# LN2 of tile 0 between additions, tiles 7 to 10 normed in another order and turned by transfers, casts and slabs moved, last block of three tiles

### What does this kernel compute?

```python
def ffn(x, U, V, W1, b1, W2, b2):                 # D = 2048, 8 experts of rank 64
    h = relu(einsum('bsd,de->bse', x, W1) + b1)
    alpha = softmax(einsum('bse,ek->bsk', h, W2) + b2, axis=-1)
    vx = einsum('krd,bsd->bskr', V, x)
    uvx = einsum('kdr,bskr->bskd', U, vx)
    return einsum('bsk,bskd->bsd', alpha, uvx)

def attention(x, Wq, Wk, Wv, Wo):                 # 16 heads of 128
    q, k, v = (split_heads(x @ W) for W in (Wq, Wk, Wv))
    s = einsum('bhsd,bhtd->bhst', q, k) * 128 ** -0.5 + mask   # blocks of 64, |bi - bj| <= 2
    return merge_heads(einsum('bhst,bhtd->bhsd', softmax(s), v)) @ Wo

x = x + 0.5 * ffn(layernorm(x), U, V, W1, b1, W2, b2)
x = x + attention(layernorm(x), Wq, Wk, Wv, Wo)
x = x + 0.5 * ffn(layernorm(x), U, V, W1, b1, W2, b2)    # x: (4, 4096, 2048) float32
```

### Which lines change?

- LN2 of tile 0 is put between the additions of the first block, its norm on ACT, and x of tile 7 is loaded behind it. LN1 of tile 7 then stands ahead of LN2 of tiles 1 and 2; LN2 of tiles 3 and 4 and the norms and turns of tiles 7 to 10 have other places in the second block; tile 7 is turned by a transfer and no longer by PE, and tile 10 before V and no longer within it.
- The casts of W1 to DRAM: 4, 8 and 4 in the second, third and fourth block, where 8 and 8 stood in the third and fourth.
- At the start of the attention one half-row view of `Pn[0]` is cleared in place of three whole buffers, ahead of LN2 of tiles 14 and 15. LN2 of tile 16 and its turn move from the first to the second group of tiles.
- In the first pair of heads the slabs of the next pair are loaded from the third group on, one for each projection; Wo is cast from the second pair on.
- In the last layer the block of two tiles comes before the last block of three.

```diff
@@ -574,7 +574,7 @@
         if t not in norm_b:
             flush_ln()
         free = [first.v_done[place[t]]] if t in before else []
-        if t < 5 or t == 7:
+        if t < 5:
             xnT_tok[t] = norm.turn(*norm_b[t], xnTa, place[t], free)
         else:
             xnT_tok[t] = norm.turn_dma(S(f"tx{place[t]}"), *norm_b[t], xnTa, place[t], free)
@@ -590,6 +590,13 @@
             if then:
                 then()
         pending.append(apply)
+
+    def ln2_act(t, new):
+
+        st = norm.shift(*norm.stats(xa(t), x_add[t], minus=True))
+        ln2_b[t] = b, tok = norm.apply_act(xa(t), st)
+        x_free[t % 7] = (tok, x1_tok[t])
+        load_x(new, "gpsimd")
 
     def ln2_store(t):
         if t not in ln2_b:
@@ -653,7 +660,8 @@
                       (7, call(ln1_turn, 3)), (9, call(ln1_turn, 4)),
                       (36, call(ln1, 5)), (39, call(ln1, 6)), (41, flush_ln)])
     run_items(0, items, hooks)
-    vu_a(0, at_hooks([(("v", 1), call(ln1_turn, 5)), (("v", 2), call(ln1_turn, 6))]))
+    vu_a(0, at_hooks([(("v", 1), call(ln1_turn, 5)), (("v", 2), call(ln1_turn, 6)),
+                      (("u", 0), lambda: ln2_act(0, 7))]))
 
 
     copy_tok = {}
@@ -670,21 +678,21 @@
     def ln2_load(t, new):
         ln2(t, call(load_x, new, "gpsimd"))
 
-    for t in range(3):
-        ln2_load(t, 7 + t)
-    flush_ln()
+    ln1_half(7)
+    ln2_load(1, 8)
+    ln2_load(2, 9)
     items = [(s, e) for s in (0, 1) for e in range(16)]
     hooks = at_hooks([
-        (4, call(ln2_store, 0)), (7, call(ln2_store, 1)), (9, call(ln2_store, 2)),
-        (9, call(ln1_half, 7)), (10, call(ln2_load, 3, 10)), (10, flush_ln),
-        (11, call(ln1_act, 7)), (11, call(ln1_half, 8)), (13, call(ln1_turn, 7)),
-        (13, call(ln2_load, 4, 11)), (13, flush_ln), (17, call(ln1_act, 8)),
-        (18, call(ln2_store, 3)), (20, call(ln1_turn, 8)), (22, call(ln1_half, 9)),
-        (23, call(ln2_store, 4)), (26, call(ln1_act, 9)), (27, call(ln1_half, 10)),
-        (29, call(ln1_turn, 9)), (31, call(ln1_act, 10))]
-        + [(3 + 4 * i - i // 7, call(copy_vu, i)) for i in range(8)])
+        (1, call(ln2_store, 0)), (2, call(ln2_load, 3, 10)), (3, call(ln2_load, 4, 11)), (3, flush_ln),
+        (4, call(ln1_half, 8)), (5, call(ln1_act, 7)), (6, call(ln1_turn, 7)),
+        (7, call(ln2_store, 1)), (9, call(ln2_store, 2)), (9, call(ln1_half, 9)),
+        (11, call(ln2_store, 3)), (13, call(ln2_store, 4)), (15, call(ln1_half, 10)),
+        (18, call(ln1_act, 8)), (20, call(ln1_turn, 8)), (22, call(ln1_act, 9)),
+        (24, call(ln1_turn, 9)), (27, call(ln1_act, 10)), (29, call(ln1_turn, 10))]
+        + [(3 + 4 * i - i // 7, call(copy_vu, i)) for i in range(8)]
+        + [(5 + 8 * i, call(copy_w1, i)) for i in range(4)])
     run_items(1, items, hooks)
-    vu_a(1, at_hooks([(("v", 1), call(ln1_turn, 10))]))
+    vu_a(1, {})
 
 
     slab_tok = {}
@@ -789,8 +797,10 @@
             pairs.append(((5, 7, 9)[i], call(ln1, t)))
             pairs.append((9 + 2 * i, call(ln1_turn, t)))
         pairs.append((5 if last_blk else 10, flush_ln))
-        if blk in (2, 3):
-            pairs += [(2 * i + 1, call(copy_w1, 8 * (blk - 2) + i)) for i in range(8)]
+        if blk == 2:
+            pairs += [(2 * i + 1, call(copy_w1, 4 + i)) for i in range(8)]
+        if blk == 3:
+            pairs += [(2 * i, call(copy_w1, 12 + i)) for i in range(4)]
 
         if blk == len(BLOCKS) - 2:
             pairs += [(8 + i, lambda i=i: slab_part("k", 10, i, e=8 + i)) for i in range(8)]
@@ -810,9 +820,6 @@
 
 
     p.stage("attention")
-    ln2(14)
-    ln2(15)
-    flush_ln()
     events = {}
     slot = [0]
     S_ended = [[tbank["ended"][1 - tbank["at"]]], [banks5.ended[4], first.plg_ended]]
@@ -826,8 +833,11 @@
 
     p.wait("vector", copy_tok["vu"])
     p.wait("scalar", copy_tok["vu"])
-    for b in range(3):
-        p.op("vector", lambda e, b=b: e.memset(Pn[b][:, :], 0.0))
+
+    p.op("vector", lambda e: e.memset(view(Pn[0], 0, (384, 2), (1, 128)), 0.0))
+    ln2(14)
+    ln2(15)
+    flush_ln()
     units = [0]
     last_unit = {}
 
@@ -979,23 +989,26 @@
             for n, (kind, k) in enumerate(work):
                 if (kind, pr, g) != ("k", 0, 0):
                     proj(kind, pr, g, k)
-                if pr < PAIRS - 1 and g > 0 and n % 2 == 0:
-
-                    for q in range(2 if n == 0 else 1):
-                        if parts_due:
-                            load_slab(*parts_due.popleft(), proj_done[(pr, g)])
-                if pr < PAIRS - 1 and g == 0 and n < 5 and wo_casts:
+
+
+                if pr == 0 and g > 1:
+                    due = int(n < 6)
+                else:
+                    due = 0 if pr in (0, PAIRS - 1) or g == 0 or n % 2 else 2 if n == 0 else 1
+                for q in range(due):
+                    if parts_due:
+                        load_slab(*parts_due.popleft(), proj_done[(pr, g)])
+                if 0 < pr < PAIRS - 1 and g == 0 and n < 6 and wo_casts:
                     cast_wo(*wo_casts.popleft(), proj_done[(pr, g)])
                 if pr == PAIRS - 1 and parts_due:
                     load_wo(*parts_due.popleft(), proj_done[(pr, g)])
-                if pr == 0 and g == 0:
-                    if n == 3:
+                if (pr, g) == (0, 0) and n in (3, 5):
+                    turn_xn2({3: 14, 5: 15}[n], last_v)
+                if (pr, g) == (0, 1) and n in (2, 5):
+                    if n == 2:
                         ln2(16)
                         flush_ln()
-                        turn_xn2(14, last_v)
-                    if n == 5:
-                        turn_xn2(15, last_v)
-                    if n == 6:
+                    else:
                         turn_xn2(16, last_v)
                 between()
             next_units(pr, g, slot[0])
@@ -1076,7 +1089,7 @@
     norm_c = Norm(Pool(xnc))
     tbank["ended"] = [S_ended[0][0]] * 2
     norm_c_b, xnTc_tok = {}, {}
-    ORDER = [3, 4, 5, 0, 2, 1]
+    ORDER = [3, 4, 5, 0, 1, 2]
     place_c = {}
     for i, g in enumerate(ORDER):
         for k in range(QGROUPS[g][1]):
```

### What did one profiled run look like?

How to read it: one execution, slowest core, us unless ns; L and a number is a source line. 1 busy time by engine, 2 the same in 40 slices (tenths; PEclk the granted TensorE clock), 3 DMA queues, 4 the chain that set the end, 5 groups by cost and what they waited for, 6 DMA issues and landing times.

```text
span 1796.6 us, 34598 instructions; the slowest of 8 cores (1774.4 to 1796.6 us)
## 1 busy us (share of the span) xinstructions
PE 1726.2 (96%) x12544; PEld 1140.8 (64%) x12544; DVE 786.1 (44%) x1631; ACT 404.8 (23%) x998; POOL 222.4 (12%) x373
## 2 busy tenths in 40 slices
PE   3999899899799999999999999999999999999998
PEld 3876655455577777777777777775444455575555
DVE  5036475344455454545454555545213333153421
ACT  2311311111133333333333333332000011111111
POOL 2001121121111111111111111121000110011000
PEclk9999899999899999999999999999999999999999
DMA  9947877989957574757565556678681553264321
GB/s 210 180 91 229 209 251 176 201 156 182 106 83 103 74 107 76 105 80 94 83 93 94 81 84 81 117 175 254 213 315 49 144 161 127 57 182 129 104 78 55
DMA packets 288583, 242.07 MB, mean 135 GB/s; under 512 B 219808, under 2 KB 260768, under 8 KB 277536
## 3 DMA queue, kind: packets, MB, share of 16 engines
q1 hardware_dynamic: 238096, 121.27, 31.2%
q0 software_dynamic: 44848, 100.19, 29.0%
q10 hardware_dynamic: 5472, 18.40, 3.2%
HBM read 164.74 MB, written 77.07 MB: 135 GB/s over the span
## 4 chain that ended last, share of the span: by engine, by line
PE 85%; DMA 6%; DVE 4%; SPq 2%; issue 1%; ACT 1%; POOL 0%; DVEq 0%; ACTq 0%; POOLq 0%
PE R L745 25%; PE R L390 16%; PE R L735 13%; PE R L1027 12%; PE R L472 4%; PE pX L390 4%; PE R L443 4%; PE R L892 2%; DMA xnTa<-xna 2%; DVE lnb L310 2%; SPq L102 2%; DMA Xa<-x 2%; DMA W1a<-w 2%; PE pX L472 1%; PE pX L852 1%; PE pS L852 1%
## 5 line engine op out<-in xcount | busy, mean ns | idle before, releaser
L735 PE MATMUL R<-wvS,xn2T 128*128 128x256 bf16 x2176 | 253.4, 274 | 6.2 <-ACT Kb L752 6.2
L745 PE MATMUL R<-xn2T,wkS 128*128 128x384 bf16 (+1 forms) x1536 | 251.5, 317 | 0.0
L745 PE MATMUL R<-xn2T,wqS 128*128 128x384 bf16 (+1 forms) x1536 | 239.1, 309 | 0.0
L735 PEld LDWEIGHTS R<-wvS,xn2T 128*128 128x128 bf16 x2176 | 213.2, 98 | 37.5 <-issue 6.5
L390 PE MATMUL R<-xnTa,W1a 128*128 128x256 bf16 (+2 forms) x1632 | 209.1, 288 | 28.5 <-DMA xnTa<-xna 12.6
L1027 PE MATMUL R<-Wo,Ob 128*128 128x512 bf16 x1024 | 222.2, 379 | 0.0
L745 PEld LDWEIGHTS R<-xn2T,wkS 128*128 128x128 bf16 x1536 | 150.1, 98 | 82.1 <-issue 0.6
L745 PEld LDWEIGHTS R<-xn2T,wqS 128*128 128x128 bf16 x1536 | 150.4, 98 | 74.5 <-issue 1.2
L390 PEld LDWEIGHTS R<-xnTa,W1a 128*128 128x128 bf16 x1632 | 142.6, 101 | 77.3 <-issue 34.3
L390 PE MATMUL R<-xnTc,W1c 128*128 128x384 bf16 (+1 forms) x1232 | 185.3, 308 | 0.0
L1027 PEld LDWEIGHTS R<-Wo,Ob 128*128 128x128 bf16 x1024 | 100.1, 98 | 119.6
(11 more groups left out here) (94 smaller groups left out, 1664.1 us busy)
## 6 DMA issues: line engine op xcount, KB each, us to landing
y<-Xc SPq DMA_DIRECT2D x16, 1024.0 KB, 3.9
x1d<-Xa SPq DMA_DIRECT2D x14, 1024.0 KB, 4.3
Xa<-x POOLq DMA_DIRECT2D x10, 1024.0 KB, 10.6
Xc<-x1d POOLq DMA_DIRECT2D x9, 1024.0 KB, 14.9
W1a<-w POOLq DMA_DIRECT2D x16, 512.0 KB, 44.2
w1b<-W1a ACTq DMA_DIRECT2D x16, 512.0 KB, 9.4
wkS<-wk POOLq DMA_DIRECT2D x64, 128.0 KB, 3.6
wqS<-wq POOLq DMA_DIRECT2D x64, 128.0 KB, 4.0
```

The lines of the kernel that those rows point to most:

```text
L735: tok = p.mm(lambda e, c=c, o=o: e.matmul(bank[:, 0:256], xn2T[:, o:o + 128], wvS[s][:, c * 256:(c + 1) * 256], start=(c == 0), stop=(c == ...
L745: tok = p.mm(lambda e, c=c: e.matmul(bank[:, 0:w], wS[:, c * 256 + k * 128: c * 256 + (k + 1) * 128], view(xn2T, a * D + c * 128, (D, n), ...
```

### What were the times without the change?

| | |
|---|---|
| time, 3 runs | 1987.72, 1796.43, 1979.18 us (median 1979.18) |
| profiled execution | 1798.14 us |
| its span, core 0, the slowest | 1796.6 us (cores 1774.4 to 1796.6) |
| granted clock, mean by core | 0.989 to 0.994 |
| PE busy | 1726.2 us, 96% |
| DVE, ACT, POOL busy | 44%, 23%, 12% |
| from 582 to 1228 us | PE busy 646.00 of 646.00 us |

### Faster or slower?

The edit hardly moved the run time (-0.46%).

| | before | after |
|---|---|---|
| times beside each other, us | 1796.43, 1794.23, 1797.87 | 1789.93, 1787.08, 1785.45, 1789.28, 1788.21 |
| ratio of the times | | 0.9954 (0.9936 to 0.9972) |
| profiled execution, us | 1798.14 | 1789.93 |
| its slowest span | 1796.6, core 0 | 1788.4, core 1 |
| its spans, fastest to slowest core | 1774.4 to 1796.6 | 1775.6 to 1788.4 |

The kernel is faster by 0.46%, about 8 us of the 25 that were forecast. In a later comparison of the same two kernels the ratio was 0.9970 (0.9946 to 0.9994).

A forecast was written before the change was run, and what follows sets the result against it. PE was busy 96% of the span, so only its gaps, 34.0 us together, could be won. Terms 4 + 4 + 6 + 10 - 2 + 3 + 4 = 29 on core 0, counted as 25 off 1796.4: 1771 us, 1756 to 1789.

The forecast's parts named there:

- Tile 7, 4 us to win: First layer: x of tile 7 arrives some 10 us sooner, taking most of the 5.0 us wait for its norm; 4 us.
- Tile 10, 4 us to win: First layer: tile 10 is turned before V, not behind its transfers, so its 3.8 us of waiting is gone; 4 in the sum.
- the way to a slower kernel: First layer: a late load of tile 7 delays LN2, later loads and ReLUs, about 1805 us; chance of slower 0.03.
- The fifth block's wait, 6 us to win: First layer: of 8.8 us waiting for a turned tile, four casts fewer and none beside the turn take about 6.
- The start of the attention, 10 won and 2 paid back: Attention's start: moving tile 16's LN2 and turn and the Wo casts wins 10 of 13.2 us; tile 16 then costs about 2.
- The last block of three, 3 us to win: Last layer: the last block of three covers the first turn of the block of two; 3 us.
- The clock, 4 us to win: PE's clock, which sinks after each gap, together with PE's own turning of tile 7, gives about 4 us more.

### Why was the prediction right in its direction and wrong in its size?

The change won 0.46% (0.28 to 0.64), some 8 us, of a forecast 25. The main cause: the part in the first layer, forecast to win 14 of the 29 us of the sum (4 for tile 7, 4 for tile 10, 6 for the fifth block), makes the kernel slower. Alone on the kernel before it took 1800.6 us against 1791.5, a ratio of 1.0055 (1.0027 to 1.0083), and with it put back as before, all else changed, the kernel took 1778.8 us, 0.9928 of the kernel before (0.9906 to 0.9950). So the rest, to which the sum gives the other 15 us, won 12.7 alone, and the first layer took half of it back. Term by term:

- **Tile 7, 4 us to win.** Right as far as it goes: PE's wait for its norm, 3.57 us as a mean of the eight cores, is gone, and its load, which the prediction had some 10 us sooner and which started 23 us sooner, was in time (DVE began its statistics 0.17 us behind the last addition). The step that failed is that the earlier load was counted as free. Issued 1.4 us ahead of the turn of tile 4's z, it stretched that turn's landing from 4.6 us to 9.8 (means over the cores), and PE waited 4.65 us (mean of the cores) where it had waited for nothing. With the load issued behind the turn, that wait was 0.24 us (5.00 in the kernel after run beside it), and the kernel took 1782.4 us for 1785.8.
- **Tile 10, 4 us to win.** Wrong in sign. It was to be turned ahead of V, and was; but the wait of the third block for its turned tiles rose from 3.41 us to 5.5 to 7.0 (three profiles of the kernel after, 3.56 with the first layer's part put back). The prediction looked at the place of the turn in the queue and not at the loads: tile 9's starts at 177.4 us instead of 169.8, and those of tiles 10 and 11 start 1.6 us apart instead of 10.5. The turns of this block then take 19.4, 16.8 and 18.8 us in the median to land (cores 0, 1 and 4), 7.0, 10.4 and 9.5 before. How much of that is the loads and how much the casts moved there was not tried. With the norms of tiles 8 to 10 on DVE the first two turns landed quickly (median 5.7 us), the last still took 21 to 23 us on these cores and PE waited 6.60: it is the last turn that PE waits for.
- **Nothing was put down for ACT's ReLUs.** PE's wait for them rose from 1.68 to 6.45 us. The norms of tiles 8 to 10 stand in ACT's queue among the ReLUs, and they now wait longer for x: 2.05 and 3.52 us of idle ACT before two of them. With those three norms applied on DVE the wait was 0.00 on all cores, and the kernel took 1778.8 us instead of 1785.2 to 1788.2. The prediction did name late loads with ReLUs behind them as the way to a slower kernel, but hung them on tile 7's load; it was the loads behind it that came late. With tile 7's load held back, what it feared shows in small: DVE waits 5.71 us for that load and PE 8.66 us for ReLUs.
- **The fifth block's wait, 6 us to win.** Right in what it won: 8.8 us on core 0, 4.95 as a mean, became 0.00 on all eight cores. With the first layer's part put back, casts of W1 included, it was 2.26, from 0 to 9.5 by core. That it is the casts, as the prediction has it, and not another piece of that part, was not tried.
- **The start of the attention, 10 won and 2 paid back.** Right in kind, off in size. The K copy's 6.20 us went on every core. The turned softmax's 7.0 was read on core 0 alone; the mean of the cores was 3.06, and five of them had none. That wait went on every core too; what the kernel after waits for turned softmaxes, 0.43 to 1.69 us, lies behind 500 us, where there had been next to none, and why it came was not tried. LN2 of tile 16 costs 3.8 us in its new place and not 2, as far as the timeline shows it: its statistics and norm hold DVE from 453.41 to 459.3 us, the next softmax follows, and Q's scaling stands behind both, so that PE gets the bank for its next K only at 461.88 us, 3.82 us late. By the means that is 6.2 + 2.2 - 3.9 = 4.5 us (2.2 is 3.06 less 0.86, the mean of the three profiles of the kernel after; 3.9 is the same for Q's scaling), not 8.
- **The last block of three, 3 us to win.** Right: 3.11 us as a mean became 0.29.
- **The clock, 4 us to win.** Nothing in the whole: its mean over cores and runs was 0.992 both before and after. With the first layer's part put back it was 0.994, and with that part alone 0.990. An estimate from these: 0.002 of the 1726 us of busy PE is 3 to 4 us, so the rest of the change may well have won what was forecast, and the new gaps of the first layer, with slow matmuls behind them (5.30 us for 3.62), spent it.

A second error lies under all terms. The sum was read from core 0, the slowest, whose gaps were the largest, and only 4 us were taken off for the other cores. Core 0 had waited 12.6 us for turned tiles and core 7 14.3, cores 1 and 3 to 5 only 4.5 to 5.2. The change evened the cores out: the slowest profiled span fell by 8.2 us, the mean by 2.3, and in the later comparisons the time fell by 6.3 and 5.7 us and the mean by 0.4 and 1.2. In the comparison with most runs, the kernel before had 1791.5 us in time but 1779.0 as a mean of its cores; a gain of 25 us in time means a slowest core at 1766.5, 12.5 us under what had been the mean, and even the kernels with 0.9927 and 0.9928 have a mean of 1772.6 and 1771.0.

The Trainium skill, page "DMA: Bandwidth & Descriptors", section "Issuing engines are not separate DMA queues", says that transfers started by ScalarE, SyncE or GpSimd run on the same 16 DMA engines and interleave. The trace agrees: a load issued by POOL held up a turn issued by SyncE, 9.8 us to landing against 5.7 with the load held back. The sum had no term for it.

What stays open: which transfers lengthen the third block's turns, why the z turn still lands about 1 us later than before (5.7 us against 4.6, means over the cores) with the load held back, what the small waits for turned softmaxes behind 500 us come from, and whether holding tile 7's load back and the norms on DVE would add up, which was not run.

### What carries over to other kernels?

A load that is moved forward is not free because its buffer is: look up which small transfer, with PE waiting behind it, is in flight in the next ten microseconds, and let the load wait for that one, unless something that the load feeds is then late itself (here 2.3 of 4.8 us came back that way). Before an operation that waits for a load is put on an in-order engine, look at what else that engine owes PE; if another engine idles on the same data (DVE here), the operation belongs there. And read a kernel of several cores by the mean of the cores as well as by the slowest: a gap that only the slowest core has can be won in full and still move the time by only the distance to the next core.

### What did the runs show of the hardware?

- A turn of 128 by 512 bf16, which took at most 4.4 to 5.0 us to land on the cores of the kernel before, took 8.6 to 12.1 us on all cores of three profiles with one 1 MB load issued 1.4 us ahead of it, and 4.4 to 6.3 us with the load held back. So one large transfer added about 4 us in the mean (9.8 against 5.7) to a small one that followed it from another engine.
- The cores of one execution of the kernel before lie 22 us apart at mean clocks of 0.989 to 0.994, and much of the difference sits where transfers are waited for: PE's waits for turned tiles and turned softmaxes together are 4.5 and 5.6 us on the two fastest cores (1774.4 and 1779.2 us) and 16.4 and 19.8 us on the two slowest (1792.6 and 1796.6 us); core 4 is the exception, with 16.6 us at 1786.1. The K copy's wait was 6.2 us on all eight.
- PE's granted clock fell where PE had gaps: from 420 to 485 us it was 0.87 to 0.89 on the three cores of the kernel before that were busy 47.95 to 52.78 us, 0.95 on the five busy 58.7 to 58.8 us, and 0.95 to 1.00 on the eight of the kernel after, busy 61.1 to 61.2 us.
